# First attention layer: scores computed a second time in transposed form, row maxima subtracted by matmuls, probabilities no longer turned

### What is the reference?

```python
q = split_heads(layernorm(x) @ Wq); k = split_heads(layernorm(x) @ Wk)
v = split_heads(layernorm(x) @ Wv)                      # 16 heads x 16
scores = q @ k.T / sqrt(16)
scores = where(causal, scores, -inf)
ctx = softmax(scores, axis=-1) @ v
x = x + merge_heads(ctx) @ Wo + bo
```

### What does the change do?

`layer0_attention` calls a new function, `causal_attention`; the old one stays for the third layer. In the new function the 20 key-by-query tiles of a head (10 per sequence) are laid into 5 banks of 512 columns ("packs"). Each head's scores are computed twice: query by key (`natural`), only for the row maximum, and key by query (`cross`). The row maxima are split into three bfloat16 parts on GpSimd, turned by one matmul, and subtracted from the second scores by 20 small matmuls over 24 rows with a constant of -1 entries. The exponential then gives probabilities that already stand with the keys on the partitions, so nothing is turned; the row sum comes from a column of ones beside the values (17 columns per part for 16). hi is copied by ScalarE and lo subtracted by GpSimd for four packs of five, both are done by VectorE for the fifth. Stacked rows hold 6 products of parts where they held 8; four slots of heads are kept for two, rings of five for buffers of two, and the head loop is unrolled.

```diff
-def attention(nc, c, name, q_chunks, k_chunks, v_chunks, w_out, scale, before, bias, band, extra_loads):
+def causal_attention(nc, c, name, q_chunks, k_chunks, v_chunks, w_out, scale, before, bias, extra_loads):
...
+    SLOTS_HEADS = 4
+    head_loaded = [c.sem(name + f"_head_loaded{i}") for i in range(SLOTS_HEADS)]
+    own = lambda n, shape, dt=F32: c.part_sb(n, shape, dt)
+    VW = HD + 1
+    PACKS = 5
+    TOTAL = PACKS * NH
+    RING = 5
+    ROWS = HD * 6
+    LINES = PARTS3 * QTOK
+    c.xn = own("xn", [P, NT, D])
+    parts = [[own(f"parts{a}{m}", [P, PARTS3, TOK], BF16) for m in range(DC)] for a in range(2)]
+    stacked = own("stacked", [P, SLOTS_HEADS, 2, TOK], BF16)
+    v_parts = own("v_parts", [P, NT, NH, PARTS3, VW], BF16)
+    probs = own("probs", [P, RING, SEQ])
+    hi, lo = own("hi", [P, RING, SEQ], F16), own("lo", [P, RING, SEQ], F16)
+    shift_parts = own("shift_parts", [P, 2, PARTS3, QTOK], BF16)
+    shiftT = own("shiftT", [P, 2, P], BF16)[0:LINES]
+    minus = own("minus", [P, QTOK, P], BF16)[0:LINES]
+    rowmax = own("rowmax", [P, 2, QTOK])
+    shift_rest = own("shift_rest", [P, 2, QTOK])
+    csum, inv = own("csum", [P, QTOK, VW]), own("inv", [P, QTOK])
+    ctx = own("ctx", [P, NT, D])
+    ctxT = own("ctxT", [P, 2, D])
+    rest = own("rest", [P, 4, SEQ])
+    causalT = own("causalT", [P, P], BF16)
+    NATURAL, TURNED, CROSS, CTX = c.bank[0:2], c.bank[2], c.bank[3:6], c.bank[6:8]
...
+    NATURAL_PACKS = [[(0, 3, 0)], [(0, 2, 0), (0, 0, 384)], [(1, 3, 0)], [(1, 2, 0), (1, 0, 384)],
+                     [(0, 1, 0), (1, 1, 256)]]
+    CROSS_PACKS = [[(0, 0, 0)], [(0, 1, 0), (0, 3, 384)], [(1, 0, 0)], [(1, 1, 0), (1, 3, 384)],
+                   [(0, 2, 0), (1, 2, 256)]]
+    SPLIT_BY_DVE = [PACKS - 1]
+    width = lambda m: SEQ - m * P
+    by_dve = lambda g: g % PACKS in SPLIT_BY_DVE
+    pool_splits = lambda g: sum(not by_dve(j) for j in range(g + 1))
+    dve_splits = lambda g: sum(by_dve(j) for j in range(g + 1))
+    SHIFT_LAG, CROSS_LAG = 7, 8
+    EXP_LAG = CROSS_LAG
+    LOW_LAG, VALUES_LAG = EXP_LAG + 1, EXP_LAG + 3
+    CONTEXT_LAG = VALUES_LAG + PACKS
+    STEPS = TOTAL + CONTEXT_LAG
...
-            def load_head(h, slot):
-                for a in range(2):
-                    for i in range(PARTS3):
-                        n = min(PARTS3, 8 - PARTS3 * i)
-                        rows = c.parts_dram[a][:, bass.ds(h * HD, HD), :]
-                        src = rows[0:n] if a == 0 else rows[i:i + 1].to_broadcast([n, HD, TOK])
-                        at = i * PARTS3 * HD
+            def load_head(h):
+                slot, at = h % SLOTS_HEADS, 0
+                for i in range(PARTS3):
+                    n = PARTS3 - i
+                    for a in range(2):
+                        all_rows = c.parts_dram[a][:, h * HD:(h + 1) * HD, :]
+                        src = all_rows[0:n] if a == 0 else all_rows[i:i + 1].to_broadcast([n, HD, TOK])
                         sp.dma_start(stacked[at:at + n * HD, slot, a, :], src)\
                             .then_inc(head_loaded[slot], 16)
+                    at += n * HD
...
-            for slot in range(2):
-                load_head(slot, slot)
-            for m in range(1, DC):
-                for a in range(2):
-                    store_parts(m, a)
+            for h in range(SLOTS_HEADS - 1):
+                load_head(h)
+            for a in range(2):
+                store_parts(1, a)
             sp.wait_ge(s["stored"], 16 * 2 * DC)
-            with sp.Fori(1, TURNS) as hp:
-                for slot in range(2):
-                    sp.wait_ge(s["scores_ready"], U * hp - U + QTOK * (slot + 1))
-                    load_head(2 * hp + slot, slot)
+            load_head(SLOTS_HEADS - 1)
+            for h in range(SLOTS_HEADS, NH):
+                sp.wait_ge(s["cross_done"], PACKS * (h - SLOTS_HEADS + 1))
+                load_head(h)
+        @block.gpsimd
+        def _(pool):
+            link = linker(pool, s["shift_step"])
+            pool.memset(v_parts[:, :, :, 1:PARTS3, HD:VW], 0.0)
+            pool.memset(v_parts[:, :, :, 0, HD:VW], 1.0)
+            pool.memset(causalT, 0.0)
+            link(pool.memset(minus, 0.0))
+            pool.affine_select(out=causalT, in_=causalT, compare_op=ALU.is_ge, fill=-1e30, base=0,
+                               pattern=[[1, P]], channel_multiplier=-1)
+            for i in range(PARTS3):
+                link(pool.affine_select(out=minus, in_=minus, compare_op=ALU.not_equal, fill=-1.0,
+                                        base=-QTOK * i, pattern=[[-1, QTOK], [0, P]], channel_multiplier=1))
+            pool.nop().then_inc(s["lines_set"], 1)
+            def shift(h):
+                slot = h % 2
+                at = lambda i: shift_parts[:, slot, i, :]
+                pool.wait_ge(s["max_done"], PACKS * (h + 1))
+                if h >= 2:
+                    pool.wait_ge(s["shift_turned"], h - 1)
+                link(pool.tensor_copy(at(0), rowmax[:, slot, :]))
+                link(pool.tensor_tensor(shift_rest[:, 0, :], rowmax[:, slot, :], at(0), ALU.subtract))
+                link(pool.tensor_copy(at(1), shift_rest[:, 0, :]))
+                link(pool.tensor_tensor(shift_rest[:, 1, :], shift_rest[:, 0, :], at(1), ALU.subtract))
+                pool.tensor_copy(at(2), shift_rest[:, 1, :]).then_inc(s["shift_ready"], 1)
+            def low(g):
+                pool.wait_ge(s["hi_ready"], pool_splits(g))
+                if g >= RING:
+                    pool.wait_ge(s["pv_done"], g - RING + 1)
+                pool.tensor_tensor(lo[:, g % RING, :], probs[:, g % RING, :], hi[:, g % RING, :], ALU.subtract)\
+                    .then_inc(s["lo_ready"], 1)
+            for t in range(STEPS):
+                if t % PACKS == PACKS - 1 and t // PACKS < NH:
+                    shift(t // PACKS)
+                g = t - LOW_LAG
+                if 0 <= g < TOTAL and not by_dve(g):
+                    low(g)
...
+            def natural(t):
+                h, p = divmod(t, PACKS)
+                slot, S = h % SLOTS_HEADS, NATURAL[t % 2]
+                if p == 0:
+                    pe.wait_ge(head_loaded[slot], 96 * (h // SLOTS_HEADS) + 96)
+                if t >= 2:
+                    pe.wait_ge(s["max_done"], t - 1)
+                for n, (b, i, at) in enumerate(NATURAL_PACKS[p]):
+                    q0, wide = b * SEQ + i * P, (i + 1) * P
+                    pe.matmul(S[:, at:at + wide], stacked[0:ROWS, slot, 0, q0:q0 + P],
+                              stacked[0:ROWS, slot, 1, b * SEQ:b * SEQ + wide],
+                              start=(n == 0), stop=False, skip_group_check=True)
+                    last = pe.matmul(S[:, at + i * P:at + wide], c.identb, c.causal, start=False,
+                                     stop=True, skip_group_check=True)
+                last.then_inc(s["natural_done"], 1)
+            def turn_shift(h):
+                pe.wait_ge(s["shift_ready"], h + 1)
+                if h:
+                    pe.wait_ge(s["shift_placed"], h)
+                pe.matmul(TURNED[0:LINES, 0:P], shift_parts[:, h % 2, :, :].rearrange("p i u -> p (i u)"),
+                          c.identb, start=True, stop=True).then_inc(s["shift_turned"], 1)
+            def cross(g):
+                h, p = divmod(g, PACKS)
+                slot, S = h % SLOTS_HEADS, CROSS[g % 3]
+                if g >= 3:
+                    pe.wait_ge(s["probs_ready"], g - 2)
+                for n, (b, m, at) in enumerate(CROSS_PACKS[p]):
+                    k0, q0, wide = b * SEQ + m * P, b * SEQ + m * P, width(m)
+                    pe.matmul(S[:, at:at + wide], stacked[0:ROWS, slot, 1, k0:k0 + P],
+                              stacked[0:ROWS, slot, 0, q0:q0 + wide], start=(n == 0), stop=False,
+                              skip_group_check=True)
+                    last = pe.matmul(S[:, at:at + P], c.identb, causalT, start=False, stop=False,
+                                     skip_group_check=True)
+                last.then_inc(s["cross_done"], 1)
+            def subtract_max(g):
+                h, p = divmod(g, PACKS)
+                S = CROSS[g % 3]
+                pe.wait_ge(s["shift_placed"], h + 1)
+                for b, m, at in CROSS_PACKS[p]:
+                    for i in range(m, SEQT):
+                        last = pe.matmul(S[:, at + (i - m) * P:at + (i - m + 1) * P], minus[:, b * SEQT + i, :],
+                                         shiftT[:, h % 2, :], start=False, stop=True, skip_group_check=True)
+                last.then_inc(s["cross_shifted"], 1)
+            def values(g):
+                h, p = divmod(g, PACKS)
+                if by_dve(g):
+                    pe.wait_ge(s["dve_split"], dve_splits(g))
+                else:
+                    pe.wait_ge(s["lo_ready"], pool_splits(g))
+                if p == 0 and h >= 2:
+                    pe.wait_ge(s["ctx_ready"], h - 1)
+                first = p == 0
```

(227 more changed lines are left out.)

### What does the profiler show before the change?

How to read it: one execution, slowest core, us unless ns; L and a number is a source line. 1 busy time by engine, 2 the same in 40 slices (tenths; PEclk the granted TensorE clock), 3 DMA queues, 4 the chain that set the end, 5 groups by cost and what they waited for, 6 DMA issues and landing times. The chain is left out here.

```text
span 1685.6 us, 24791 instructions
## 1 busy us (share of the span) xinstructions
PE 1371.5 (81%) x8069; PEld 1022.8 (61%) x8103; DVE 853.6 (51%) x2049; ACT 682.7 (40%) x1655; POOL 253.3 (15%) x624
## 2 busy tenths in 40 slices
PE   5477669997888595567667999999479999999967
PEld 3355456776354583344446876665368877888756
DVE  6477755554758655788975432122232233322234
ACT  4477723332522342566753322222233433333323
POOL 0000000000025300000000531222014343332110
PEclk9798879997979697778877999999589999999988
DMA  8211102110000000311107811221500000000000
GB/s 285 88 52 53 45 26 85 56 38 0 1 1 1 1 1 6 116 42 49 46 17 207 316 39 32 38 35 25 184 1 1 1 1 1 0 0 1 1 0 25
DMA packets 44640, 80.76 MB, mean 48 GB/s; under 512 B 10888, under 2 KB 26120, under 8 KB 43024
## 3 DMA queue, kind: packets, MB, share of 16 engines
q1 hardware_dynamic: 39968, 74.59, 13.1%
q0 software_dynamic: 4592, 5.13, 2.0%
HBM read 62.99 MB, written 16.72 MB: 47 GB/s over the span
## 5 line engine op out<-in xcount | busy, mean ns | idle before, releaser
L357 PE MATMUL bank<-ident,layer_attention_work 128*128 128x128 f32 x640 | 148.5, 339 | 84.4 <-DVE layer_attention_work L476 53.9
L357 PEld LDWEIGHTS bank<-ident,layer_attention_work 128*128 128x128 f32 x640 | 83.2, 165 | 148.4 <-ACT layer_attention_work L420 70.4
L470 DVE TENSOR_REDUCE layer_attention_work<-bank 128x1 f32<-128x128 f32 (+3 forms) x256 | 125.0, 488 | 49.9 <-PE bank L350 44.7
L430 ACT ACTIVATE layer_attention_work<-bank 128x128 f16<-128x128 f32 (+3 forms) x256 | 112.0, 437 | 94.5 <-PE bank L367 93.4
L420 ACT ACTIVATE layer_attention_work<-bank,layer_attention_work 128x128 f32<-128x128 f32 (+3 forms) x256 | 134.3, 525 | 25.7 <-DVE layer_attention_work L470 25.1
L2511 PEld LDWEIGHTS bank<-layer_attention_kv,layer_attention_probs 128*128 128x128 f32 x1024 | 133.1, 191 | 16.3 <-issue 5.3
L2560 ACT ACTIVATE layer_attention_probs<-bank 128x512 f32<-128x512 f32 x128 | 76.5, 597 | 158.8 <-PE bank L2500 156.2
L2511 PE MATMUL bank<-layer_attention_kv,layer_attention_probs 128*128 128x129 f32 x1024 | 135.6, 275 | 2.1 <-DVE layer_attention_o_tok L2617 1.8
L2500 PE MATMUL bank<-layer_attention_qT,layer_attention_kT 128*128 128x512 f32 x384 | 129.8, 446 | 1.4 <-DVE layer_attention_kT L2603 1.4
L476 DVE TENSOR_TENSOR layer_attention_work<-bank,layer_attention_work 128x128 f16<-128x128 f32 (+3 forms) x256 | 123.1, 481 | 5.6 <-ACT layer_attention_work L430 4.0
L347 PE MATMUL bank<-layer_attention_big 128*128 128x128 bf16 (+3 forms) x224 | 71.4, 319 | 42.4 <-DMA layer_attention_big<-qk_parts 42.4
(11 more groups left out here) (362 smaller groups left out, 2647.4 us busy)
## 6 DMA issues: line engine op xcount, KB each, us to landing
layer_experts_experts<-in_l_routed SPq DMA_DIRECT2D x8, 1920.0 KB
layer_attention_big<-qk_parts SPq DMA_DIRECT2D x128, 96.0 KB
qk_parts<-layer_attention_big SPq DMA_DIRECT2D x8, 768.0 KB, 7.7
layer_attention_big<-qk_parts SPq DMA_DIRECT2D x64, 64.0 KB
layer_experts_combine_b<-combine_weights SPq DMA_DIRECT2D x8, 512.0 KB, 4.2
layer_experts_ring<-in_l_shared SPq DMA_DIRECT2D x10, 384.0 KB, 5.0
sorted_rows<-zerob SPq DMA_DIRECT2D x1, 2944.0 KB, 13.8
layer_experts_rows<-sorted_rows SPq DMA_DIRECT2D x23, 128.0 KB, 2.0
```

The source lines that it names most:

```text
L357: last = pe.transpose(T_BANKS[k % 2][:, m * P:(m + 1) * P], probs[:, k % 2, m * P:(m + 1) * P], c.ident)
L430: act.activation(hi[:, k % 2, 0:n], T_BANKS[k % 2][:, 0:n], ACT.Copy)\
L470: dve.tensor_reduce(negmax[:, at], S, AX.X, ALU.max, negate=True)\
```

### How long did it take before?

| what | value |
|---|---|
| time, median of 3 runs | 1680.18 us (1679.86 to 1684.52) |
| the profiled execution | 1687.32 us, span 1685.6 us |
| mean granted TensorE clock, whole span | 0.893 |
| busy over the span: PE, DVE, ACT, POOL | 1371.5, 853.6, 682.7, 253.3 us |
| stacked scores of the first attention, first to last | 51.7 to 210.9 us |

### Did it help?

The edit cost 1.4% of the run time.

The changed kernel took 1705.88 us in the median (1704.26 to 1708.91, 4 runs), beside 1682.35 us for the kernel before on the same chip: a ratio of 1.0141 with a 95% interval of 1.0113 to 1.0168, so 1.4% slower. The profiled execution has a span of 1707.2 us where it was 1685.6, and a mean granted clock of 0.849 where it was 0.893.

A forecast was written before the change was run, and what follows sets the result against it. Four nearly even engines, TensorE fullest, were to bound the head loop: 7.6 us per head, 122 us for 16, plus about 7 to fill and drain, 129 for 160. That gave 1649 us, 1630 to 1672 in 8 of 10 cases.

The forecast's parts named there:

- TensorE's term in the sum: Head loop: TensorE's 93 weight loads of 106 ns, overlapped by mostly shorter matmuls, take 7 to 8 us per head.
- four nearly even engines: Head loop after the change, per head: ScalarE 5.4 us, VectorE 6.2, GpSimd 6.4, TensorE 7 to 8.
- The total: Whole kernel: 1649 us, from a head loop of 129 us for 160, a gain of 31 us.
- The terms for single instructions: Head loop: exponentials about 600 ns, row maxima 683 ns for 512 columns, GpSimd's subtractions 1252 ns each.
- The way to be slower that was named: Head loop: GpSimd and VectorE disturb each other, GpSimd sets 11.4 us per head, about 1709 us; slower by over 0.3%: 0.08.
- the chain between the engines: Head loop before: five passes between engines with two buffers, paced by VectorE and ScalarE at about 75%, 10.1 us per head.

### Why was the prediction wrong?

**The main cause: TensorE's clock stayed at its lower level, 1.2 GHz, through the whole head loop, because the new matmuls use few of the array's 128 rows.** The change gave TensorE scores over 96 rows and a subtraction over 24, where it had scores over 128 rows and float32 turns over 128. In the loop the granted clock was 0.50, where it was 0.86 before, over the same 100 us from 75 to 175. With zeros added so that the same matmuls run over all 128 rows, the same columns and the same work elsewhere took 1654.8 us at a clock of 0.99, instead of 1705.9 us at 0.50: 51 us, which is more than the whole loss of 23.5 us and leaves that kernel 26 us below the kernel before. In the profiled executions the feed-forward part behind this attention starts at 212.66 us instead of 259.50, 46.8 us earlier; the few microseconds beyond that arose in later parts, whose code is the same. Busy time of each engine from 75 to 175 us, then the clock, in the kernel before, in the changed kernel, and in the changed kernel with all these matmuls over 128 rows:

```profile
75.00:175.00 100.00, 71.50 (x756) 51.66 (x765) 77.69 (x192) 74.36 (x240) 0.00 (x0) 0.86 0.14 52
...
75.00:175.00 100.00, 100.00 (x824) 59.89 (x821) 54.94 (x117) 44.71 (x80) 49.40 (x81) 0.50 0.12 37
...
75.00:175.00 100.00, 74.78 (x1189) 58.17 (x1206) 85.02 (x169) 64.02 (x117) 72.67 (x112) 0.99 0.14 46
```

Six kernels were run: the one before, the changed one, three with zero rows added to it and one without the subtraction. All six start the loop at 0.50 (50 to 52.5 us), behind a stretch in which TensorE stood idle. From 65 to 67.5 us the other five are at 1.00, and the changed kernel is still at 0.50. It also keeps small pauses around the 24-row matmuls, but these are not the main cost: with only the scores padded to 128 rows they stay, the clock is 0.88, and the time falls by 41 of the 51 us.

**The step that failed was TensorE's term in the sum, 7 to 8 us per head, priced at the clock of before, 0.82.** It took the clock of the old mix of matmuls for the new one. A head has 11,896 columns; at 1.2 GHz they take 9.9 us, with the pauses around the 24-row matmuls and the turned maximum 11.4, and the trace has 11.3 us per head. TensorE became the bottleneck, busy for 25.0 us of 25, and four nearly even engines became one full and three waiting ones. The term was also built on weight loads, 93 of 106 ns, which is 9.9 us, and was lowered to 7 to 8 without a working. Columns bound the engine: the starts of matmuls of 128 columns are 0.11 us apart.

**That an engine is busy did not keep its clock up.** The Trainium skill, page "TensorE: Matmul & The Clock Gate", section "What's actually happening", says that the gate follows how busy TensorE has recently been, and that sustained work brings the full clock. This case's trace disagrees: busy for 100 us of 100 at 0.50 in the changed kernel, and with only zero rows added, busy for 75 us of 100 at 0.99. The measurement decides: what the matmuls use of the array counts too. That the profile counts the pauses as busy does not change this. Worked out from the columns, TensorE streamed for 9.9 of 11.3 us in the changed kernel, and for 5.0 of 7.8 us at the full clock in the one with the zero rows. It is the addressed rows, not the data in them, since the added rows are zeros.

**The loss of the float32 turns does not explain the low clock.** The three kernels with zero rows added, and the one with the subtraction left out, have no float32 turn in the loop either, and have clocks of 0.88 to 0.99 there. What the turns did to the clock of the kernel before was not tried alone.

**The total held once the clock was up, but partly by luck.** The forecast was 7.6 us per head and 1649 us. With the matmuls padded to 128 rows, and so at the full clock, the kernel took 7.8 us per head in the steady stretch, 8.07 us over all, and 1654.8 us. But the 7.6 rested on four engines nearly even, with TensorE the fullest at 7 to 8 us. The busy times of that kernel from 75 to 175 us, divided by 100 / 7.8 heads, are 5.8 us for TensorE, 6.6 for VectorE, 5.0 for ScalarE and 5.7 for GpSimd: TensorE's term was too large there, and no engine is full. The terms for single instructions hold in the changed kernel: exponentials of 597 ns for about 600, a maximum over 512 columns of 681 ns for 683, GpSimd's subtraction 1167 ns for 1252.

**The way to be slower that was named did not happen.** The prediction had GpSimd and VectorE disturb each other until GpSimd set the pace at 11.4 us per head and 1709 us. The time came out near that, for another reason: GpSimd's subtraction kept 1167 ns, and it waited for 56.5 us for ScalarE, which waited for TensorE. The two engines can disturb each other, but mostly at VectorE's cost: in the kernel padded to 128 rows 11 of VectorE's 13 subtractions took 1.52 us instead of 0.69.

**The loop before was told incompletely.** The prediction put its pace down to the chain between the engines. In its trace TensorE also waited for 30.9 us, in 10 waits, for stacked rows from DRAM; in the changed kernel it waited for 14.6 us in 5. The first wait, ahead of the loop, is among them in both. The four slots in place of two may thus be a part of what the change gains at the full clock; that was not tried alone.

**What stays open:** how the rows enter the clock's decision, and whether used columns of the array enter it in the same way. The runs show that rows move the clock, not by what rule. Rows are not all: the kernel before used 128 rows throughout and had 0.86. Also open is why the parts behind this attention, with the same code, take some microseconds more or less from execution to execution; differences of a few microseconds between the totals above may rest on that.

### What carries over to other kernels?

Before a matmul is moved to a smaller contraction, or small matmuls are added to a loop, read the granted clock beside TensorE's busy time: here, busy without a gap at a clock of 0.50 meant that the work was there and the clock was not. Then run the same matmuls over all 128 rows, with zeros in the free ones; it adds no column, and here it was worth 51 us in 1706. Price TensorE's columns at both clock levels, and if the other engines are the limit only at the higher one, the clock is part of the design.

### What did the runs show of the hardware?

A loop on TensorE was busy without a gap in the profile for 150 us, from 75 to 225 us, and stayed at 1.2 GHz. Of the four kernels with the same loop otherwise, from 75 to 175 us, the one with scores over 96 rows and subtraction over 24 had 0.50, with scores over 128 and subtraction over 24 it was 0.88, with 96 and 128 0.90, with 128 and 128 0.99.

A group of matmuls over 24 rows, between matmuls over 128, brought a pause on either side: 0.13 and 0.11 us at the lower clock (38 groups of four in the changed kernel, all within 0.01 us), about 0.1 us each at the higher. In the kernel whose matmuls were padded to 128 rows the same group starts 0.05 us after the mask before it, which is the mask's columns and no more:

```profile
132.46 0.22 PE L408 MATMUL bank<-layer_attention_causalT,identb 128*128 128x128 bf16 x1
...
132.51 0.39 PE L419 MATMUL bank<-layer_attention_shiftT,layer_attention_minus 128*128 128x128 bf16 x4
```

VectorE's and GpSimd's subtractions lengthen each other when they overlap, mostly VectorE's. The tile `lo` in the kernel whose matmuls were padded to 128 rows, 80 to 175 us (durations in ns as least, median, most):

```profile
L342 POOL TENSOR_TENSOR layer_attention_lo<-layer_attention_probs,layer_attention_hi x48: 1149/1158/1444, 82.3 to 172.0; 128x512 f16<-128x512 f32 x48
L547 DVE TENSOR_TENSOR layer_attention_lo<-layer_attention_probs,layer_attention_hi x13: 691/1524/1526, 78.9 to 173.5; 128x512 f16<-128x512 f32 x13
```

VectorE's subtraction, both inputs in SBUF, took about 1524 ns in 11 of 13 cases, each begun about 0.45 us into a GpSimd subtraction of 1444 ns; in the other two, with none beside it, 691 ns. It is the overlap and not the clock: with only the scores padded to 128 rows, at a clock of 0.88, none of 12 overlapped and each took 691 ns, as in the changed kernel. The Trainium skill, page "SBUF — State Buffer", section "Who interferes with whom", says that a VectorE instruction with two SBUF inputs contends with a GpSimd instruction that reads SBUF; the trace agrees. It costs VectorE 1524 - 691 = 833 ns of a head of 7.8 us, and VectorE is the fullest engine there; whether the loop would be shorter without it was not tried.
